# Two cross-attention layers: the order of the opening, of the layer change and of the last steps

**Profiler page.** How to read it: one execution, slowest core, us unless ns; L and a number is a source line. 1 busy time by engine, 2 the same in 40 slices (tenths; PEclk the granted TensorE clock), 3 DMA queues, 4 the chain that set the end, 5 groups by cost and what they waited for, 6 DMA issues and landing times.

```text
span 1813.7 us, 52061 instructions
## 1 busy us (share of the span) xinstructions
PE 1767.0 (97%) x22111; PEld 1426.7 (79%) x22111; DVE 1196.9 (66%) x2905; ACT 778.1 (43%) x1569; POOL 424.1 (23%) x521
## 2 busy tenths in 40 slices
PE   8999999999999999998999999999999999999998
PEld 5668888888888888885467788888888888888874
DVE  5776677767676767554654376767676767676763
ACT  3244555454554546443222243435344444354441
POOL 3032333424333334221100112112121212121220
PEclk9999999999999999999999999999999999999999
DMA  7643434343434344334127232314142323232311
GB/s 287 138 147 116 136 132 147 114 137 110 130 118 121 120 119 129 118 116 174 58 35 198 92 84 68 102 45 134 44 133 52 113 71 106 62 112 70 96 48 46
DMA packets 123727, 198.37 MB, mean 109 GB/s; under 512 B 41720, under 2 KB 110728, under 8 KB 116776
## 3 DMA queue, kind: packets, MB, share of 16 engines
q1 hardware_dynamic: 118168, 165.80, 32.2%
q10 hardware_dynamic: 5328, 29.24, 4.3%
HBM read 133.91 MB, written 60.88 MB: 107 GB/s over the span
## 4 chain that ended last, share of the span: by engine, by line
PE 87%; DVE 7%; ACT 2%; issue 2%; DMA 1%; POOL 0%; ACTq 0%; SPq 0%; DVEq 0%
PE proj L540 60%; PE proj L506 6%; PE pv L689 6%; PE st L666 4%; PE rows L646 4%; PE rows L540 3%; PE rows L647 2%; DVE wparts L1364 1%; ACT arena L1040 1%; DVE arena L1386 1%; DVE w_hl L1386 1%; DMA cbuf<-wq_dram 1%; ACT arena L1039 1%; PE rows L734 0%; DVE mx L1579 0%
## 5 line engine op out<-in xcount | busy, mean ns | idle before, releaser
L540 PE MATMUL proj<-w_hl,cbuf 128*128 128x128 f16 x9600 | 602.3, 219 | 0.0
L540 PE MATMUL proj<-cbuf,w_hl 128*128 128x322 f16 (+1 forms) x3840 | 591.6, 300 | 1.3 <-DVE arena L1554 1.0
L540 PEld LDWEIGHTS proj<-w_hl,cbuf 128*128 128x128 f16 x9600 | 549.7, 98 | 1.9
L540 PEld LDWEIGHTS proj<-cbuf,w_hl 128*128 128x128 f16 x3840 | 367.5, 97 | 165.0 <-issue 1.3
L1276 POOL TENSOR_TENSOR arena<-arena 128x400 f16<-128x400 f32 x240 | 234.9, 979 | 900.4 <-ACT arena L1040 900.4
L1039 ACT ACTIVATE arena<-st,rs 128x400 f16<-128x400 f32 x480 | 287.4, 599 | 290.9 <-DVE st L1680 170.6
L1040 ACT ACTIVATE arena<-st,rs 128x400 f32<-128x400 f32 x480 | 285.9, 596 | 0.0
L1015 ACT ACTIVATE arena<-proj 128x323 f16<-128x323 f32 (+1 forms) x160 | 70.7, 442 | 497.9 <-PE proj L540 497.9
L1599 DVE TENSOR_TENSOR arena<-arena 128x400 f16<-128x400 f32 x240 | 141.6, 590 | 129.5 <-ACT arena L1040 125.9
L1680 DVE TENSOR_TENSOR st<-st,sem_t 128x400 f32<-128x400 f32 x240 | 135.3, 579 | 90.6 <-PE st L666 88.9
L689 PE MATMUL pv<-arena 128*128 128x34 f16 (+3 forms) x3840 | 191.8, 189 | 2.2 <-DVE arena L1599 1.2
(11 more groups left out here) (168 smaller groups left out, 1646.1 us busy)
## 6 DMA issues: line engine op xcount, KB each, us to landing
arena<-k_dram SPq DMA_DIRECT2D x240, 185.2 KB, 3.6
k_dram<-arena SPq DMA_DIRECT2D x160, 161.2 KB, 2.0
raw<-ctx_dram SPq DMA_DIRECT2D x16, 1290.0 KB, 7.7
c_dram<-cbuf SPq DMA_DIRECT2D x16, 1290.0 KB, 7.3
cbuf<-c_dram SPq DMA_DIRECT2D x12, 1290.0 KB
cbuf<-w_dram ACTq DMA_DIRECT2D x24, 640.0 KB, 6.7
arena<-q_dram SPq DMA_DIRECT2D x48, 125.0 KB, 2.6
cbuf<-c_dram ACTq DMA_DIRECT2D x2, 2580.0 KB
```

The lines of the kernel that those rows point to most:

```text
L540: mm = nc.tensor.matmul(out, x[a](k), w[b](k), start=(k == 0 and m == 0), stop=(k == KT - 1 and m == 2))
```

**Starting point.**

| | before |
|---|---|
| time, median of 3 runs | 1813.83 us |
| time of the profiled execution | 1815.84 us |
| its span in the profile | 1813.7 us |
| TensorE matmuls, busy | 1767.0 us (97%) |
| VectorE, busy | 1196.9 us (66%) |
| ScalarE, busy | 778.1 us (43%) |
| GpSimd, busy | 424.1 us (23%) |
| TensorE's share of the chain that ended last | 87% |
| TensorE busy from 0 to 150 us | 137.6 us |
| TensorE busy from 840 to 1000 us (the layer change) | 147.4 us |
| TensorE busy from 1760 us to the end at 1814 us | 44.2 us |
[...]

**Computes.**

```python
text, ip = ctx[:, :77], ctx[:, 77:]
q = hidden @ Wq                                   # (8, 100, 640)
k, v = text @ Wk, text @ Wv
k_ip, v_ip = ip @ Wk_ip, ip @ Wv_ip
out = attend(q, k, v) + attend(q, k_ip, v_ip)     # per head, softmax over its own keys
# layer 2 only:
#   text_probs = softmax(q @ k.T * scale)         # all channels, no heads
#   sem = ((text_probs @ text) @ ip.T) * scale    # added at half weight to the ip logits
#   ip probabilities are multiplied by a mask over the 100 queries
x = out @ Wo + bo + x
```

**Patch.** The change acts at four places and leaves the arithmetic as it is.

- Opening, transfers: the first half of `x` comes in three pieces of 1, 2 and 2 channel tiles, each with its own semaphore; both halves of the text go onto ScalarE's queue behind `wq`; the second half of `x` waits for the text's first half. The 44 warm-up matmuls on a zeroed tile are gone.
- Opening, order: the text's turn stands behind the fourth q tile in place of the fifth. VectorE's and ScalarE's chores (weight maxima, splits, context maxima) stand between all halves of the text products. `weight_turn(0, 1)` and `weight_turn(0, 3)` come half a product earlier. A third `vt` buffer lies in `sem_t`.
- Layer change: the last window interleaves pieces of output tiles with scores and weighing, begins the next layer's first q tile in it, and ScalarE empties all q tiles between halves of the weight split. In the second layer's opening, the text and semantic turns stand earlier, and SyncE fetches the second context.
- Last steps: the same `last_window`, with pieces of the second half's first output tile in it; the window before it cuts its output tiles as well. In the first layer's windows with g = 1 the key product is cut after 3 and 6 of its 8 parts in place of 2 and 5.

```diff
-            sp.dma_start(x_first, x_d[0]).then_inc(x_in[0], 16)
-            sp.dma_start(raw[:, 0:TH], text_d[:, 0:TH]).then_inc(text_in[0], 16)
+            for n, (a, b) in enumerate(X_PIECES):
+                sp.dma_start(x_first[:, a:b], x_d[0][:, a:b]).then_inc(x_piece[n], 16)
             sp.dma_start(const[:], const_d).then_inc(const_in, 16)
             sp.dma_start(bias[:], bias_d).then_inc(const_in, 16)
             sp.dma_start(mask[:], mask_d).then_inc(const_in, 16)
+            sp.wait_ge(text_in[0], 16)
             sp.dma_start(x_late, x_d[1]).then_inc(x_in[1], 16)
...
+            def x_ready(l, half, k):
+
+                if l:
+                    bank_done(pe, "out", 0, half, k)
+                elif half == 0:
+                    for n, (a, _) in enumerate(X_PIECES):
+                        if k == a:
+                            pe.wait_ge(x_piece[n], 16)
...
+            def last_window(l, u):
+
+                def next_product(first, last):
+                    if l:
+                        out_tile(l, 1, 0, range(first, last))
+                    else:
+                        q_tile(1, 0, 0, range(first, last))
+
+                out_tile(l, 0, 2, range(2))
+                score_tile(u, 0)
+                out_tile(l, 0, 2, range(2, 3))
+                score_tile(u, 1)
+                out_tile(l, 0, 2, range(3, CT))
+                score_tile(u, 2)
+                out_tile(l, 0, 3, range(2))
+                score_tile(u, 3)
+                o_turn(u - 1)
+                out_tile(l, 0, 3, range(2, 4))
+                weigh(u, 0)
+                score_tile(u, 4)
+                out_tile(l, 0, 3, range(4, CT)), out_tile(l, 0, 4, range(1))
+                weigh(u, 1)
+                score_tile(u, 5)
+                out_tile(l, 0, 4, range(1, 3))
+                weigh(u, 2)
+                out_tile(l, 0, 4, range(3, CT))
+                weigh(u, 3)
+                next_product(0, 2)
+                weigh(u, 4)
+                next_product(2, 4)
+                weigh(u, 5)
...
-            pe.wait_ge(warm, 1)
-            for n in range(WARM):
-                nc.tensor.matmul(st[:, n % 2, 0:P], mxh[:, 0:P], mxh[:, 0:P], start=True, stop=True)
-            for c in range(CT):
+            for c in range(CT - 1):
                 q_tile(0, 0, c)
             pe.wait_ge(const_in, 48)
             pe.wait_ge(ready, 2)
             turn(ts, t_chain, 1, "text")
-            q_tile(0, 1, 0)
+            q_tile(0, 0, CT - 1)
             weight_turn(0, 0)
-            for c in range(1, CT):
+            for c in range(CT):
                 q_tile(0, 1, c)
-            kt_unit(0, 0)
+            kt_unit(0, 0, (0,))
             weight_turn(0, 1)
-            for g in range(1, G):
-                kt_unit(0, g)
+            kt_unit(0, 0, (1,))
+            kt_unit(0, 1), kt_unit(0, 2)
             weight_turn(0, 2)
+            kt_unit(0, 3), kt_unit(0, 4)
             vt_unit(0, 0), vt_unit(0, 1)
             turn(cs, ctx_chain, 1, "ctx", 0)
             vt_unit(0, 2)
             turn(qs, q_chain, 1, "q", 0)
             vt_unit(0, 3), vt_unit(0, 4)
             pe.wait_ge(w_low, 12)
-            for c in range(2):
-                bank_done(pe, "vt", 0, TT - 1, c)
-                k_part(0, c, 0, KT)
+            bank_done(pe, "vt", 0, TT - 1, 0)
+            k_part(0, 0, 0, KT)
             weight_turn(0, 3)
+            bank_done(pe, "vt", 0, TT - 1, 1)
+            k_part(0, 1, 0, KT)
             for c in range(2):
                 k_part(1, c, 0, KT)
-            odd_unit(0)
+            odd_part(0, 0), odd_part(0, 1)
...
-            q_tile(1, 0, 0)
+            q_tile(1, 0, 0, range(4, CT))
+            q_tile(1, 0, 1)
             o_turn(STEPS - 1)
-            q_tile(1, 0, 1)
+            q_tile(1, 0, 2)
             weight_turn(1, 0)
-            for c in range(2, CT):
+            for c in range(3, CT):
                 q_tile(1, 0, c)
             for c in range(CT):
...
-            out_tile(1, 1, 0, range(CT - 1))
+            out_tile(1, 1, 1, range(4))
             o_turn(2 * STEPS - 1)
-            out_tile(1, 1, 0, range(CT - 1, CT))
-            for c in range(1, CT):
+            out_tile(1, 1, 0, range(4, CT)), out_tile(1, 1, 1, range(4, CT))
+            for c in range(2, CT):
                 out_tile(1, 1, c)
...
-            act.dma_start(raw[:, TH:], text_d[:, TH:]).then_inc(text_in[1], 16)
+            for h in range(2):
+                act.dma_start(raw[:, h * TH:(h + 1) * TH], text_d[:, h * TH:(h + 1) * TH]).then_inc(text_in[h], 16)
             load_weight(0, 0)
             q_tile(0, 0, 0), q_tile(0, 0, 1)
             load_weight(0, 1)
-            q_tile(0, 0, 2), q_tile(0, 0, 3), q_tile(0, 0, 4)
+            q_tile(0, 0, 2), q_tile(0, 0, 3)
             act.wait_ge(t_chain, 5)
             for k in range(4):
                 split_text(k)
-            q_tile(0, 1, 0)
+            q_tile(0, 0, 4)
             for k in range(4, KT):
                 split_text(k)
+            q_tile(0, 1, 0)
+            split_weight(0, 0, (0, 1))
             q_tile(0, 1, 1)
-            split_weight(0, 0, (0, 1))
-            q_tile(0, 1, 2)
             split_weight(0, 0, (2, 3))
-            q_tile(0, 1, 3), q_tile(0, 1, 4)
+            q_tile(0, 1, 2), q_tile(0, 1, 3)
             load_weight(0, 2)
-            kt_unit(0, 0), kt_unit(0, 1)
+            q_tile(0, 1, 4)
+            kt_unit(0, 0)
             split_weight(0, 1, (0, 1))
-            kt_unit(0, 2)
+            kt_unit(0, 1)
             split_weight(0, 1, (2, 3))
-            kt_unit(0, 3), kt_unit(0, 4)
+            kt_unit(0, 2), kt_unit(0, 3)
+            split_weight(0, 2, (0, 1))
+            kt_unit(0, 4)
+            split_weight(0, 2, (2, 3))
             vt_unit(0, 0)
...
-            k_unit(0, 0), k_unit(0, 1)
-            split_weight(0, 3)
+            k_unit(0, 0)
+            split_weight(0, 3, (0, 1))
+            k_unit(0, 1)
+            split_weight(0, 3, (2, 3))
             k_unit(1, 0), k_unit(1, 1)
...
-            q_tile(1, 0, 0)
+            q_tile(1, 0, 0), q_tile(1, 0, 1)
             o_turn(STEPS - 1)
-            q_tile(1, 0, 1)
-            row_filled(act, "oT", STEPS - 1)
-            split_weight(1, 0)
+            q_tile(1, 0, 2)
+            split_weight(1, 0, (0, 1))
+            q_tile(1, 0, 3)
+            split_weight(1, 0, (2, 3))
+            q_tile(1, 0, 4)
             load_weight(1, 2)
-            for c in range(2, CT):
-                q_tile(1, 0, c)
             split_weight(1, 1)
...
-            weight_parts(0, 0, (0, 1))
+            weight_parts(0, 0, (0,))
             turned_max(ts, "text")
             scale_chain(ts, t_chain, 0, ts[:, 4:5], ts[:, 5:6])
+            weight_parts(0, 0, (1,))
+            text_low(0)
             weight_parts(0, 0, (2, 3))
             weight_max(0, 0)
-            text_low(0), text_low(2)
+            text_low(2)
             weight_scale(0, 0)
             for k in (4, 6, 7):
                 text_low(k)
             weight_lows(0, 0, range(4))
             weight_parts(0, 1, range(4))
             weight_max(0, 1)
-            kt_unit(0, 0)
+            weight_parts(0, 2, (0,))
+            kt_unit(0, 0, (0,))
             weight_scale(0, 1)
-            kt_unit(0, 1)
-            weight_lows(0, 1, (0, 1))
-            weight_parts(0, 2, (0, 1))
-            kt_unit(0, 2)
-            weight_lows(0, 1, (2, 3))
-            weight_parts(0, 2, (2, 3))
-            kt_unit(0, 3)
+            weight_parts(0, 2, (1,))
+            kt_unit(0, 0, (1,))
+            weight_lows(0, 1, (0,))
+            kt_unit(0, 1, (0,))
...
             weight_max(0, 3)
             q_split(0)
-            k_unit(0, 0), k_unit(0, 1)
+            k_unit(0, 0)
             weight_scale(0, 3)
-            weight_lows(0, 3, range(4))
-            k_unit(1, 0), k_unit(1, 1)
+            weight_lows(0, 3, (0,))
+            k_unit(0, 1)
+            weight_lows(0, 3, (1,))
+            k_unit(1, 0)
...
```

The window before the last, on TensorE (`more` holds, `more2` does not):

```diff
                 else:
-                    out_tile(l, 0, 0)
+                    out_tile(l, 0, 0, range(2))
                 weigh(u, 3)
                 max_scores(n, 1)
                 if more2:
...
+                else:
+                    out_tile(l, 0, 0, range(2, 4))
                 weigh(u, 4)
                 max_scores(n, 2)
...
                 else:
-                    out_tile(l, 0, 1)
+                    out_tile(l, 0, 0, range(4, CT)), out_tile(l, 0, 1, range(2))
                 weigh(u, 5)
                 max_scores(n, 3)
...
+                else:
+                    out_tile(l, 0, 1, range(2, CT))
                 max_turn(n)
```

More of the change, by code:

```diff
@@ L47 @@
 TH = KT * TW // 2
-WARM = 44
+X_PIECES = ((0, 1), (1, 3), (3, CT))
 CB = 10400
@@ L420, in bulk @@
                     if g == 1 and i == 1:
+                        for piece in x_piece:
+                            sp.wait_ge(piece, 16)
```

(75 more changed lines are left out.)

177 lines of the change are left out of this document (88 added, 89 removed).

**Estimate beforehand.** TensorE, busy for 97% of the span, was taken to bound the kernel. The terms 1 + 5 + 4.5 + 2 + 3.9 + 1.5 sum to 17.9 us, of which 16 were kept: 1798 us, range 1789 to 1808.

**After the run.** The kernel now needs 1.1% less time.

The changed kernel takes 1793.59 us (median of 4 runs, 1792.45 to 1796.05); the kernel before took 1813.91 us beside it (4 runs, 1811.6 to 1815.81). The ratio is 0.989, with a 95% interval of 0.9873 to 0.9907, so 20.3 us were won. The forecast was 1798 us, with a range of 1789 to 1808. A second set of runs of the same kernel (experiment 9) gave 0.9895.

A forecast was written before the change was run, and what follows sets the result against it.

The forecast's parts named there:

- the 80 windows: Between the opening, layer change and last steps: the windows stay nearly as they are, so everything is decided elsewhere.
- the opening: First layer's start: 6 us won, 1 from the first 45 us and 5 from chores between the halves.
- the layer change: Between the layers: 4.5 us from a vanished wait and slow tile, and 2 us from cut output tiles, 6.5 us.
- the last steps: End of the kernel: 3.9 us from a wait and a slow tile, about 1.5 us from other waits, 5.4 us.
- the first 45 us: Start of the opening: wq landing sooner, less TensorE's loss at the first weight's turn, gives about 1 us.
- chores between the halves: Opening's text products: most of the waits of 3.1 and 1.7 us go, with a lower clock behind the first: 5 us.
- the first weight's turn would wait 4 us: Opening: the turn comes too early for its transfer, so TensorE loses about 4 us, more than the 0.75 before.
- wq landing some 3 us sooner: Opening: with the text behind wq on one queue, wq should land some 3 us sooner.
- A wait of 2.77 us for ScalarE and a tile at half clock behind it: Layer change: both should vanish, since ScalarE empties the bank before it splits the weight: 4.5 us.
- 2 us for cut output tiles: Layer change: cutting the output tiles gives 2 us, beside the 4.5 us from the vanished wait and tile.
- the wait of 2.22 us and the slow tile behind it: Last steps: the wait of 2.22 us and a tile at 5.24 us give 3.9 us.
- held back 2 us: Whole kernel: of the sum of 17.9 us only 16 were kept, as some waits would reappear at the next chore.

The follow-up runs named there:

- experiment 9: The changed kernel itself, unaltered, run once more beside later runs on the same chip: 1793.82 us, ratio 0.9895 to the kernel before.
- experiments 1 and 5: 1: changed kernel with the first layer's old opening, 1791.84 us; 5: kernel before with each of two first output tiles awaiting only its own bank, 1808.12 us.

**Why the prediction was right.**

The outcome, 20.3 us faster where 16 were forecast, lies in the forecast range of 6 to 25 us, and its kind of cause was the forecast one: TensorE bounds the kernel, the 80 windows stay as they were (1.9 us), and what is won is TensorE's idle time and its stretches at half clock, of which there were seven before and are two after. The main cause is at the ends of the two layers, where TensorE waited for banks, for evictions and between whole output tiles: from the last window but one on, the changed kernel needs 9.5 us less up to the second layer's first text product and 8.1 us less up to the end, 17.6 of the 23.3 us between the two profiled spans. But the sum was right in part by luck: the opening was priced too high by 5.9 us, and the layer change, the last steps and the second layer's opening too low by 3.0, 2.7 and 3.7 us.

- **The opening, forecast at 6 us (1 from the first 45 us and 5 from chores between the halves), gave 0.1 us.** This is the step that failed. The old opening put back into the changed kernel took 1791.84 us, the same as the changed kernel by its ratio to the kernel before (0.9893 and 0.989). That the first weight's turn would wait 4 us was forecast and measured (4.06 us), and so was wq landing some 3 us sooner (8.2 us after its issue in place of 11.6). But the forecast set wq's 3 us against the turn's as TensorE's own, and they brought 0.6: the last piece of x let TensorE go on at 12.30 us, hardly sooner than wq had at 12.84, and the first six matmuls took 4.74 us, where six of the 34 behind them take 2.1, so five q tiles ended at 27.45 us in place of 28.03. And it didn't price the half clock behind the turn's wait, 1.7 us. So 0.6 - 3.3 - 1.7 us make the 4.3 us by which the first text product came later (50.17 us in place of 45.85). The forecast's "about 1 us" isn't worked out from its parts, 3 us sooner and 3.3 us of waiting.
- **The chores between the halves of the text products gave 4.4 us, near the 5 forecast, but not as forecast.** The waits there fell only from 7.0 to 5.3 us, as new ones came, and a stretch at half clock went, which costs about 1.7 us; the last 0.9 us is not traced.
- **That the early turn cost the time was shown.** With that turn one q tile later, and nothing else changed, the first text product starts at 44.92 us, the first step 3.5 us sooner, and the kernel takes 1789.7 us (ratio 0.9862). With x in one transfer the wait stays at 4.07 us, and the time, 1792.2 us (0.9875), doesn't differ beyond the noise.
- **The layer change, forecast at 6.5 us, gave 9.5.** A wait of 2.77 us for ScalarE and a tile at half clock behind it were traced to ScalarE's order and forecast to vanish, for 4.5 us. They did. With the old order put back into the changed kernel the wait returns, even at 6.13 us, yet the stage is only 3.4 us longer, because a wait of 3.77 us for VectorE a few tiles later goes away at the same time. The other term, 2 us for cut output tiles, was too low: it passed over a wait of 1.78 us for VectorE to empty the banks and a tile of 5.29 us behind it, the same pair that the forecast read in the last steps. With that wait alone changed in the kernel before, this stage was 3.1 us shorter. How the other 3 us divide over the waits at whole tiles and maxima was not tried apart.
- **The last steps, forecast at 5.4 us, gave 8.1.** The forecast read the wait of 2.22 us and the slow tile behind it rightly, but priced only one of two slow tiles, and put the gain down to the reordering as a whole. It passed over a small edit that the diff doesn't show: before, the first output tile waited until VectorE had emptied both banks, `pe.wait_ge(v_low, 2 * (l + 1) * STEPS)`; now each of the first two tiles waits for its own bank. This edit alone, in the kernel before, gave 6.1 us (1808.1 against 1814.3), and the last steps were 5.8 us shorter. The rest of the change with the old wait gives 5.5 of the 8.1 us. The two overlap, as each fills the same gap and spares tiles at half clock.
- **The cutting of the tiles by itself is a smaller part.** With whole output tiles at their old places, and the new wait kept, the last steps are 2.3 us longer than with pieces, VectorE's order and the early start of the next tile included. Whole tiles at the places of the last pieces are worse (1807.2 us, the last steps 6.7 us longer, with waits of 2.07 and 2.61 us at the maxima and tiles at half clock behind them), but there the place has changed with the size.
- **The second layer's opening, not in the sum, gave 3.7 us.** Its waits were 6.3 us before and are 3.6 us now. It took 105.0 us in all twelve executions with the change there, against 108.8; which of the changes did it was not tried apart.
- **The forecast held back 2 us because some waits would reappear at the next chore.** They did at two places: the 3.77 us for VectorE at the layer change and 2.11 us at the context's turn in the opening. With VectorE emptying the output tiles sooner the first is gone, the stage is 5.7 us shorter, and the kernel takes 1790.0 us beside 1793.8 for the changed kernel.
- **Slow matmuls cost TensorE some 4 us in the opening.** The first six took 4.74 us at a granted clock of 1.00, 2.7 us more than six of those behind them, and the granted 0.5 behind the turn's wait cost 1.7 us more.

Three small moves that the traces suggested bring more. The weight's turn one tile later and VectorE's output tiles sooner give 1784.0 us together, and with the context's turn half a product later it is 1780.6 us, ratio 0.9818 to the kernel before, with the granted clock at 1.000 over the span.

**What to carry to other kernels.**

Where one engine bounds the kernel, list its waits, add to each the slow tiles behind it, and treat them as a set: two remedies for one gap don't add up (5.5 and 5.8 us made 8.1), and an order that is undone costs less than its own wait shows where it hides another engine's wait (3.4 us for 6.13). An operation that waits for a transfer or a chain should stand behind just as much independent work as the wait is long; moved up past that, it stalls the engine and gains nothing at its own end (the turn came at 31.3 and 31.5 us in its two places). Before a first use of two buffers, wait for each one where it is used: this single wait was worth 6.1 us. And where a run moves work as well as cutting it, a second run with whole pieces at the old places tells the two apart (2.3 and 4.4 of 6.7 us here).

**What the runs showed of the hardware.**

- In these runs the warm-up didn't secure the full pace of what came behind it. The same 44 matmuls of 128 columns (4.8 to 4.9 us, 0.11 us each, where 24 of 128 columns in a window take 1.50 us, 0.06 us each) and the same 0.8 us wait behind them were followed by a q tile of 3.62 us in the kernel before, and of 5.71 and 5.69 us in experiments 1 and 5. The granted clock reads 1.00 up to the end of these tiles in all three, so it doesn't show which of them is slow.
- The same order of instructions with the same waits of 0.9 and 0.6 us ahead ran a tile at 5.30 us in one kernel (granted clock 0.5 from 1787.4 to 1790.8 us) and at 3.60 us in two others (granted 1.00), which lack a wait of 2.22 us and a slow tile some 20 us earlier. So the waits just ahead of a tile don't settle its clock by themselves. The same opening ended between 147.7 and 152.4 us in seven executions, while the last steps took 44.7 us in each of nine: for a change of a few microseconds, compare stages.
- Two queues with work at the same time moved about the same number of packets, and so bytes by the size of a packet: from 2 to 4 us, x in rows of 8000 bytes moved 0.46 MB in 57 packets beside wq's 0.14 MB in 53, and in pieces its queue moved 0.23 MB in 139 packets beside 0.32 MB in 130; from 8 to 10 us, in rows of 3200 bytes, 0.23 MB in 71 packets beside 0.66 MB in 78. In pieces of short rows x lost its share here: its last piece let TensorE go on at 12.30 us, where the whole landed 5.9 us after its issue.
